# Causal masking of attention on GpSimd instead of TensorE, with the values product two steps behind the scores

**Trace summary.** The page is one execution under the profiler, slowest core; times in us unless marked ns, Lnnn a source line. Parts: engine busy times, 40 slices in busy tenths (PEclk is TensorE's granted clock), DMA queues, the critical chain, the costliest instruction groups (busy, mean ns, idle before and its releaser), DMA issues.

```text
span 1081.5 us, 26692 instructions
## 1 busy us (share of the span) xinstructions
PE 997.8 (92%) x11088; PEld 554.9 (51%) x11088; DVE 808.0 (75%) x1665; ACT 553.1 (51%) x1054; POOL 257.6 (24%) x246
## 2 busy tenths in 40 slices
PE   2999999999999999999899899988999989999996
PEld 2877775454444444445445454434555655555554
DVE  5887766787778877798778685237787697788675
ACT  3312213466766667666676666663344254344543
POOL 1000000000422111144111330004235245335444
PEclk9999999999999999999999999999999999999999
DMA  8455524442313531156311120023010012001002
GB/s 318 165 169 147 156 89 120 79 98 77 90 45 82 130 89 49 30 130 171 89 48 58 69 61 13 21 108 128 0 49 1 1 38 80 1 1 39 1 1 79
DMA packets 54174, 84.37 MB, mean 78 GB/s; under 512 B 9442, under 2 KB 29922, under 8 KB 53922
## 3 DMA queue, kind: packets, MB, share of 16 engines
q1 hardware_dynamic: 36370, 43.18, 12.4%
q10 hardware_dynamic: 12386, 19.42, 7.0%
q0 software_dynamic: 5296, 20.06, 6.4%
HBM read 58.52 MB, written 24.12 MB: 76 GB/s over the span
## 4 chain that ended last, share of the span: by engine, by line
PE 72%; DVE 10%; ACT 6%; issue 6%; DMA 4%; SPq 0%; POOL 0%; DVEq 0%; ACTq 0%; POOLq 0%
PE mx_ps L1339 9%; PE y_ps L1415 9%; PE sc_ps L1389 9%; PE sum_ps L1427 8%; PE qk_ps L1561 8%; PE d_ps L1477 4%; PE v_ps L1561 4%; PE d_ps L1478 4%; PE f_ps L1445 4%; DVE gu L1091 3%; ACT q_st L730 3%; PE acc_ps L1498 3%; PE acc_ps L1497 3%; PE acc_ps L1496 3%; ACT prob L741 2%
## 5 line engine op out<-in xcount | busy, mean ns | idle before, releaser
L741 ACT ACTIVATE prob<-sc_ps 128x512 f32<-128x512 f32 (+3 forms) x640 | 305.6, 533 | 195.2 <-PE sc_ps L1389 99.8
L1004 DVE TENSOR_REDUCE max_part<-mx_ps 128x1 f32<-128x512 f32 x384 | 256.6, 687 | 48.7 <-PE mx_ps L1339 44.0
L1339 PE MATMUL mx_ps<-k_st,q_st 96*32 96x512 f16 (+3 forms) x2560 | 232.9, 352 | 13.8 <-DVE max_part L1004 10.7
L1091 DVE SCALAR_TENSOR_TENSOR gu<-d_ps,sc,gu 128x512 f32<-128x512 f32 x264 | 190.9, 746 | 56.7 <-PE d_ps L1478 55.6
L1389 PE MATMUL sc_ps<-q_st,k_st 97*32 97x512 f16 (+3 forms) x2560 | 190.0, 350 | 10.1 <-ACT q_st L730 7.9
L1415 PE MATMUL y_ps<-prob,v_g 128*32 128x512 f32 (+3 forms) x1280 | 148.6, 533 | 2.9 <-ACT y L752 2.7
L1000 DVE CUSTOM_DVE_ANT_0 masked_out<-mx_ps,causal 128x128 f32<-128x128 f32 (+3 forms) x256 | 123.0, 487 | 37.8 <-PE mx_ps L1339 36.2
L1427 PE MATMUL sum_ps<-prob,ones 128*32 128x512 f32 (+3 forms) x1280 | 147.4, 530 | 0.0
L772 ACT ACTIVATE gu<-a_ps,sc 128x512 f32<-128x512 f32 x88 | 60.4, 687 | 159.6 <-PE a_ps L1478 140.8
L1339 PEld LDWEIGHTS mx_ps<-k_st,q_st 96*32 96x32 f16 x2560 | 74.7, 96 | 122.9 <-issue 41.0
L1389 PEld LDWEIGHTS sc_ps<-q_st,k_st 97*32 97x32 f16 x2560 | 75.6, 97 | 114.7 <-ACT prob L741 41.0
(11 more groups left out here) (149 smaller groups left out, 1442.8 us busy)
## 6 DMA issues: line engine op xcount, KB each, us to landing
packed<-in_packed POOLq DMA_DIRECT2D x24, 352.0 KB, 3.4
qk_parts<-qs SPq DMA_DIRECT2D x32, 256.0 KB, 2.2
mod_w<-in_wmod ACTq DMA_DIRECT2D x6, 1024.0 KB, 7.2
k_st<-qk_parts ACTq DMA_DIRECT2D x9, 512.0 KB, 5.3
q_st<-qk_parts ACTq DMA_DIRECT2D x9, 512.0 KB, 5.5
v_rows<-vf SPq DMA_DIRECT2D x16, 256.0 KB, 2.0
recip<-recip_row SPq DMA_DIRECT2D x16, 256.0 KB
y_cols<-y POOLq DMA_DIRECT2D x16, 256.0 KB, 3.8
```

What stands on the lines that cost most here:

```text
L741: nc.scalar.activation(prob[:, at % PR, j, lo(c, k):C], sc_ps[entry[0] % BR][:, lo(c, k):C], ACT.Exp).then_inc(prob_ready, 1)
L1004: nc.vector.reduce_max(max_part[:, t * HG + j, b:b + 1], mx_ps[n % XR][:, 0:w], X)\
L1091: nc.vector.scalar_tensor_tensor(out=gu[:, n % 2, s, :], in0=d_ps[m % DB][:, :], scalar=sc_gu[:, s * IT + n % IT, k:k + 1], in1=gu[:, n % ...
L1339: last = nc.tensor.matmul(mx_ps[bank][strip, 0:w], q_st[s][0:ROWM, j, q0 + m * HD:q0 + (m + 1) * HD], k_st[s][0:ROWM, j, b * C:b * C + w], ...
```

**Old kernel.**

- median time of 3 runs: 1078.68 us
- time of the profiled execution, its span: 1083.48 us, 1081.5 us
- busy over the span: PE 997.8 us, DVE 808.0, ACT 553.1, POOL 257.6
- attention steps: from about 182 to 720 us
- busy from 500 to 600 us: PE 95.13 us, DVE 78.01, ACT 66.67, POOL 21.47
- masking matmuls (L1395), 300 to 720 us: 832, busy 44.6 us, mean 220 ns
- score matmuls (L1389), whole span: 2,560, busy 190.0 us, mean 350 ns
- maxima on VectorE (L1004 and L1000): 384 of 687 ns, 256 of 487 ns
- mean granted TensorE clock: 0.991

**Computes.**

```python
attn = jnp.einsum('bhqd,bhkd->bhqk', q, k) * scale
causal = jnp.tril(jnp.ones((seq_len, seq_len), dtype=bool))
attn = jnp.where(causal, attn, -jnp.inf)
attn = jax.nn.softmax(attn, axis=-1)
y = jnp.einsum('bhqk,bhkd->bhqd', attn, v)
```

**Change tried.** The masking matmuls are gone. GpSimd sets the masked probabilities of the four heads of a diagonal step to zero, in place and in one instruction, after the exponentials and before the values product, which waits for it. The values product and the sums of a step come two steps after its scores (one before); `prob` has four buffers (three before), and the steps of work that follows a chunk's end move by one. The 24 pieces are unpacked at other steps, none of them on the diagonal, and so is the preparation of the output weights (`WO_AT`). Two buffers of the feed-forward part trade places.

```diff
-    BR, XR, PR = 3, 3, 3
+    BR, XR, PR = 3, 3, 4
+    BEHIND = 2
...
-    for n in range(NPIECE // 2):
-        PIECES_AT[START[0, 3] + 5 * n if n < 8 else START[1, 3] + 4 * (n - 8)].append(n)
-        PIECES_AT[START[2, 0] + 2 + 7 * n // 2].append(NPIECE // 2 + n)
+    PIECE_STEPS = [START[g, c] + k for g, c, ks in
+                   ((0, 3, (0, 3, 6, 9)), (1, 1, (0, 2)), (1, 2, (0, 3, 6)), (1, 3, (0, 3, 6, 9)), (2, 1, (0, 2)),
+                    (2, 2, (0, 2, 4, 6)), (2, 3, (0, 2, 4, 6, 8))) for k in ks]
+    assert len(PIECE_STEPS) == NPIECE
+    for n, at in enumerate(PIECE_STEPS):
+        PIECES_AT[at].append(n)
...
-    WO_AT = {START[LAST, 1] + 2 * k: k for k in range(KT)}
+    WO_AT = {START[LAST, 1]: 0, START[LAST, 1] + 1: 1, START[LAST, 1] + 2: 2, START[LAST, 2]: 3}
...
+    DIAGONAL = [at for at, (g, c, k) in enumerate(ROUND) if k >= TC * c]
...
-    COPIED = 0
+    COPIED = BEHIND - 1
...
+            def cut(at):
+
+                a = lo(*ROUND[at][1:])
+                pool.wait_ge(prob_ready, HG * at + HG + 1)
+                block = prob[:, at % PR, :, a:a + P]
+                nc.gpsimd.affine_select(out=block, in_=block, compare_op=ALU.is_ge, fill=0.0, base=0,
+                                        pattern=[[0, HG], [1, P]], channel_multiplier=-1).then_inc(prob_cut, 1)
+
...
             for at in range(len(ROUND)):
+                if at in DIAGONAL:
+                    cut(at)
...
-                if k == 0 and at:
-
-                    copy_out(*ROUND[at - 1][:2])
+                if k == BEHIND - 1 and at >= BEHIND:
+
+                    copy_out(*ROUND[at - BEHIND][:2])
...
                                                 q_st[s][0:ROWM + 1, j, c * C + a:(c + 1) * C],
-                                                start=True, stop=(k < TC * c), tile_position=(0, m * HD))
-                    if k >= TC * c:
-                        for m, strip in enumerate(STRIPS):
-                            last = nc.tensor.matmul(bank[strip, a:a + P], keep["identb"][:, strip],
-                                                    keep["mask_kq"][:, :], start=False, stop=True,
-                                                    tile_position=(0, m * HD))
+                                                start=True, stop=True, tile_position=(0, m * HD))
                     last.then_inc(sc_ready, 1)
...
                 pe.wait_ge(prob_ready, HG * at + HG + 1)
+                if at in DIAGONAL:
+                    pe.wait_ge(prob_cut, DIAGONAL.index(at) + 1)
...
-                if at:
-                    values_product(at - 1)
+                if at >= BEHIND:
+                    values_product(at - BEHIND)
...
-                if at:
-                    sums(at - 1)
+                if at >= BEHIND:
+                    sums(at - BEHIND)
...
-            values_product(len(ROUND) - 1)
-            sums(len(ROUND) - 1)
+            for at in range(len(ROUND) - BEHIND, len(ROUND)):
+                values_product(at)
+                sums(at)
```

More of the change, by code:

```diff
@@ L201, in attention_and_feed_forward @@
         xy = sb("xy", 16384, [P, KT, C])
-        x1 = [sb("x1_0", 187008, [P, TC, D]), sb("x1_1", 195200, [P, TC, D]), sb("x1_2", 135168, [P, TC, D])]
+        x1 = [sb("x1_0", 187008, [P, TC, D]), sb("x1_1", 195200, [P, TC, D]), sb("x1_2", 143360, [P, TC, D])]
         y_hi = sb("y_hi", 165888, [P, 2, KT, P], F32R)
@@ L206, in attention_and_feed_forward @@
         h_lo = [sb("h_lo_c0", 178176, [P, KT, C], F16), sb("h_lo_c1", 131072, [P, KT, C], F16)]
-        rows_out = sb("rows_out", 143360, [P, TC, D])
+        rows_out = sb("rows_out", 135168, [P, TC, D])
         w_dn_lo = sb("w_dn_lo_sb", 69632, [P, IT, D], F32R)
@@ L324, in attention_and_feed_forward @@
         prob_ready = sem("prob_ready")
+        prob_cut = sem("prob_cut")
         step_done = sem("step_done")
```

**Outcome.** The kernel now needs 1.7% less time.

The kernel after takes 1060.44 us (median of 4 runs, 1058.5 to 1061.73) against 1078.87 us (median of 4) for the kernel before: a ratio of 0.9832, with a 95% interval of 0.9808 to 0.9857, so 18 us less. One of the four executions before took 1788.21 us; it is left out of the ratio. The profiled execution before took 1083.48 us, 4.6 us over its median, so the spans of the two traces differ by 23.8 us, 5 us more than the medians do.

What follows compares the result with a forecast made beforehand. TensorE was taken to set the pace in attention, up to 720 us. Masking -15, unpacking places -4, VectorE's maxima +4 and the last select +0.5 gave about -14.5 us: 1,064 us, range 1,055 to 1,074.

Steps and rivals of the forecast that it cites:

- the masking matmuls' time on TensorE: Attention's 64 diagonal steps: each of 256 groups of four masking matmuls costs TensorE 0.06 us, so removal gives 15 us.
- The selects cost nothing: Diagonal steps on GpSimd: 64 selects of 0.65 us, 42 us in all, on a mostly idle engine, should be ready in time.
- The forecast's 0.5 us for the last select: End of attention: the last step's select adds about 0.5 us.
- the longer distance "brings little": Attention, values two steps behind: TensorE waited only 1.5 us for probabilities, so the distance itself brings little.
- The forecast's loss to VectorE in the diagonal steps, 4 us: Four diagonal steps: VectorE's 16 maxima need about 10.5 us, about TensorE's need without masking; 4 us given back.
- The places of the unpacking: Narrow diagonal steps: taking unpacking off them removes some of the 9.5 us waited for maxima, say 4 us.
- the strongest way to a slower kernel: Diagonal steps: GpSimd's selects come late behind unpacking or a send wait, TensorE stands 0.5 us or more each; near 1,095 us.
- +0.5 for the rest together: Everything but masking: -4 us for unpacking places, +4 us given back to VectorE, +0.5 us for the last select.

**Why the prediction was right, and which terms of it were not.**

The prediction was 1,064 us, within 1,055 to 1,074; the kernel took 1060.44 us, 18 us less than before, where 14.5 us less was forecast.

- **The main cause is the masking matmuls' time on TensorE.** The forecast counted them not by their busy time (55 us) but by how much later the next scores start, 0.06 us for each head's four, 15 us in all. That held. With masking left out of the kernel before, an undisturbed run of four diagonal steps took 10.53 us instead of 11.52, so 0.99 us for 16 heads, and 16 such runs make 15.8 us. With masking alone put back into the kernel after, the time was 1076.64 us against 1060.44, or by ratios to the kernel before 0.9947 against 0.9832, which is 12.4 us of the 18. The same run of four diagonal steps took 12.37 us with masking put back and 11.39 us without it, and over attention TensorE was busy 16.6 us longer and idle about as long. Up to 2.6 us of that difference in time may be a gap near 201 us that the profile does not explain. The Trainium skill, "TensorE: Matmul & The Clock Gate", section "Wait — 56ns, not 53.3ns?", gives 55.6 ns from start to start for one matmul of 128 columns at the full clock; the trace agrees if the four, on four strips of the array, run together (0.06 us for the four).
- **The selects cost nothing, as forecast.** 0.65 us each was estimated and 643 ns measured. Without them the kernel took 1061.38 us (ratio 0.9828 against 0.9832). The forecast's 0.5 us for the last select did not come either: it was done at 696.35 us, before TensorE reached the product that needed it at 696.54 us.
- **The step that failed: that the parts could be priced one by one, and that the longer distance "brings little".** It was read from 1.5 us of waits for probabilities. Alone the distance did bring nothing measurable (ratio 0.9988, interval 0.9968 to 1.0007). But with masking gone and unpacking moved, the kernel with values still one step behind took 1069.64 us (ratio 0.989): there the distance is worth 6 us. It is not probabilities that were waited for. In the profiled execution, the slowest of six, VectorE waited 8.1 us, four times, for the transfer of the reciprocals of the row sums, where it waited 0.9 us in the kernel after, and TensorE waited 13.2 us for maxima. Of these, 6.6 us came right behind those four waits, and 2.9 us behind one for the transfer of the row sums, which the kernel after has too. In all four kernels with values one step behind VectorE had this wait, 3.9 to 8.1 us, and in none of the five with values two steps behind was it over 0.9 us. The change moved that chain by a step together with the copies. Why the transfer then lands in time was not tried.
- **The forecast's loss to VectorE in the diagonal steps, 4 us, did not come in the kernel after.** It came where the schedule was left alone: masking left out by itself gave 4.3 us (ratio 0.996), and its trace shows where the rest went: waits for late maxima, up to 2.98 us, and the lower clock after them. The granted clock was 0.51 from 323 to 330 us. TensorE's busy time in attention fell by only 11.5 us there, and its idle time rose by 4.0 us. In the kernel after, waits for plain maxima in attention were 4.0 us against 9.9 before over the same window, though VectorE's busy time was the same, 398 us.
- **The places of the unpacking were rightly put at a few us, but within the change mostly for another reason.** Alone they gave 2.7 us, against 4 forecast; within the change, 5 us (1069.05 us with the old places). The forecast's reason was fewer waits for maxima; with the old places these were 5.0 us against 4.0. The larger part is what the forecast named as the strongest way to a slower kernel: with the old places TensorE waited 5.3 us for selects that stood behind unpacking on GpSimd. At the new places the trace has no such wait. The select was ready in time because of the new places, not because GpSimd is mostly idle.

By ratios, then: the new schedule with masking still on TensorE gives 5.7 us (0.9947), and taking the masking away in it 12.4 us more, 18.1 in all. The forecast had -15 for masking and +0.5 for the rest together. So masking was put some 3 us too high and the rest some 6 us too low; the errors partly cancelled, and in that the closeness of the sum is luck.

**What to carry to other kernels.**

Price matmuls on separate strips by the delay of the next matmul's start, not by their busy time or count. When a bounding engine gets 1 us quicker in short steps, look for in-order neighbours whose waits do not get shorter with it (a transfer's round trip, a block of unpacking): they can turn the gain into a wait, and undoing each part in turn shows which. Work handed to an idle engine is free only if nothing long stands ahead of it in that engine's order at the step where it is due.

**What the runs showed of the hardware that was not expected.**

GpSimd and VectorE slow each other in SBUF. VectorE's product of `y` and `recip`, two inputs from SBUF, took 0.68 us where GpSimd was idle, and this where it was unpacking (timeline of the kernel after):

```profile
465.35 2.24 DVE L1042 TENSOR_TENSOR y<-y,recip 128x512 f32<-128x512 f32 x1
465.49 1.54 POOL L582 TENSOR_TENSOR down_val<-code,down_scale 128x704 f32<-128x704 f16 x1
...
468.25 0.40 PE L1355 MATMUL mx_ps<-k_st,q_st 96*32 96x512 f16 x4 [1.13 <-DVE max_part L1020]
```

TensorE waited 1.13 us for the maxima behind it; the kernel after still has this collision. GpSimd's own instruction took its usual 1.54 us (1.54 to 1.56 in all eight of its kind). The other way round, a select that started at 479.13 us, while such a product ran, took 1.02 us instead of 0.63. The Trainium skill, "GPSIMD Engine Reference", section "8. Key points", says that the two engines share SBUF interfaces and contend when VectorE's instruction has two SBUF inputs; the trace agrees, with 2.24 us against 0.68. The selects were hardly touched as a whole: 634 ns in the median, two of 64 over 660 ns, 1020 ns at most.

The second finding is the price of a long wait. In the kernel before, TensorE idled 2.62 us at 601.79 us, and from 601 to 606 us its granted clock was 0.66, between its levels of 1.2 and 2.4 GHz; scores of two heads, 0.61 us at the full clock, took 1.07 us. So such a wait can cost more than its own length. Its length alone does not tell whether it does. After a wait of 1.96 us in the kernel without selects the granted clock was 0.66 (585 to 590 us). After one of 2.29 us with the unpacking at its old places (460 to 466 us) it stayed at 1.00, as it did after 2.19 us in the kernel that had only the new places (486 to 491 us).
